# Operand order, M banks and weight-sum slabs in an eight-core attention and ternary-FFN layer

### What is the reference?

```python
q, k, v = x @ Wq.T + bq, x @ Wk.T + bk, x @ Wv.T + bv      # 16 heads of 64
q, k = exp(q - max(q)), exp(k - max(k))                    # over the head
kv, k_sum = einsum('bhsd,bhse->bhde', k, v), k.sum(axis=2)
y = einsum('bhqd,bhde->bhqe', q, kv) / (einsum('bhqd,bhd->bhq', q, k_sum) + 1e-6)[..., None]
x = layernorm(x + y @ Wo.T + bo)

Wq1 = clip(round(W1 / (mean(abs(W1)) + 1e-5)), -1, 1)      # 4096 x 1024
Wq2 = clip(round(W2 / (mean(abs(W2)) + 1e-5)), -1, 1)      # 1024 x 4096
x = layernorm(x + relu(x @ Wq1.T + b1) @ Wq2.T + b2)
```

### Which lines change?

- FFN1's operands are built in the order 0, 3, 4, 6, 1, 2, 5 (`X_ORDER`), not 0 to 6; TensorE still takes the products in the order 0 to 6. The slots in which they are built start and end earlier (the last low half in slot 13 of group 0 and slot 11 of the others, not 14), high and low transposes are issued in separate slots, and the quarters of the group after next are loaded one by one near a group's end. For group 0 the same order is threaded between the last Q unit's work.
- M's 16 pieces go through eight banks instead of four, so waits between pieces move; the low halves of M are ordered otherwise on VectorE, and O-projection waits for them piece by piece.
- Four of the 64 absolute-sum slabs move from units 3 to 6 of K and V: two into unit 2, two into unit 7.
- W2's ternary steps during FFN1 are spread with one a pair up to pair 12 or 14 of a group.

```diff
-GAM_NEAR = 14
+GAM_NEAR = 16
...
 def gam_slots():
...
-                n = 2 if 2 <= m <= 5 and slot in (3, 7) else 1
+                n = 2 if slot in ((), (4, 6), (3,), (3,), (3,), (3,), (0, 1))[m] else 1
...
 def w2_schedule():
...
-        n = 0 if P < 6 else (1 if 2 <= j <= 12 else 2)
+        n = 0 if P < 6 else (1 if j < (12 if g else 14) else 2)
...
-    mbank = (p4, p5, p6, p7)
+    def m_bank(si, k):
+
+        return PB[(((4, 0, 4, 0), (0, 4, 4, 0))[si][k // 4]) + k % 4]
...
+    X_ORDER = (0, 3, 4, 6, 1, 2, 5)
+
+    def x_pos(g, i):
+
+        return NPROD * g + X_ORDER.index(i)
...
-        return (2, 4, 6, 8, 10, 12, 13) if g == 0 else (1, 3, 5, 7, 9, 11, 13)
+        return (4, 5, 7, 9, 11, 12, 13) if g == 0 else (1, 2, 4, 6, 8, 9, 11)
...
-        return (3, 5, 7, 9, 11, 13, 14) if g == 0 else (2, 4, 6, 8, 10, 12, 14)
-
-    SUM_SLOTS = (1, 2, 4, 8)
+        return (4, 6, 8, 10, 11, 12, 13) if g == 0 else (1, 3, 5, 7, 8, 10, 11)
+
+    def sum_slots(g):
+
+        return (3, 5, 7, 9) if g == 0 else (0, 2, 4, 6)
...
         for P in range(NPAIR):
             g, j = divmod(P, NJ)
             if P == 0:
                 load_quarters(1)
-            elif j == NJ - 1 and g + 2 < NG:
-                load_quarters(g + 2)
+            elif j >= (12 if g else 14) and g + 2 < NG:
+                if j == (12 if g else 14):
+                    for b in range(2):
+                        e.wait_ge(d_x1b[b], 16 * (2 * (g + 2) + 2))
+                for i in (range(j - 12, j - 11) if g else range(2 * (j - 14), 2 * (j - 13))):
+                    load_quarter_x1(g + 2, i)
+            if g + 1 < NG and j in hi_slots(g):
+                turn_hi(g + 1, X_ORDER[hi_slots(g).index(j)])
+            if g + 1 < NG and j in lo_slots(g):
+                turn_lo(g + 1, X_ORDER[lo_slots(g).index(j)])
...
-            if g + 1 < NG and j in lo_slots(g):
-                turn_hi(g + 1, lo_slots(g).index(j))
-                turn_lo(g + 1, lo_slots(g).index(j))
...
         def merged(si, ks):
...
-                if si and k in (0, 2):
-                    e.wait_ge(v_o, 4 * (NS - 1) + k + 2)
-                if k >= 4:
+                if si == 0 and k == 4:
+                    e.wait_ge(v_qe, 6 * 2)
+                elif si == 0 and k >= 8:
+                    e.wait_ge(v_ml, n - 7)
+                elif si and k in (0, 12):
+                    e.wait_ge(v_qe, 6 * (NS + 1 + k // 12))
+                elif si and k in (4, 6):
+                    e.wait_ge(v_o, 4 * (NS - 1) + k - 2)
+                elif si and 8 <= k < 12:
                     e.wait_ge(v_ml, n - 3)
...
-                bank = mbank[k % 4]
+                bank = m_bank(si, k)
...
         def o_proj(n, r):
...
-                if n % NS == 0 and c in (0, NP - 1):
-                    e.wait_ge(v_ml, 16 * si + (14 if c == 0 and r == 0 else 16))
+                if n % NS == 0 and r == 0 and (c == 0 or c >= 5):
+                    e.wait_ge(v_ml, 16 * si + max(10, 2 * c + 2))
...
-        m_lo(0, range(16))
+        m_lo(0, range(10))
         q_norm(0, 1)
+        m_lo(0, range(10, 12))
         q_lo(0, 1)
+        m_lo(0, range(12, 16))
...
             q_c21(n)
+            if n == NS + 1:
+                q_c12(n)
+                m_lo(1, range(8, 16))
             q_bias(n, 0)
             q_max(n, 0)
-            q_c12(n)
-            if n == NS + 1:
-                m_lo(1, range(8, 16))
+            if n != NS + 1:
+                q_c12(n)
...
-            if g + 1 < NG and j in SUM_SLOTS:
-                x_operand(g + 1, (0, 1, 3, 6)[SUM_SLOTS.index(j)])
+            if g + 1 < NG and j in sum_slots(g):
+                x_operand_sum(g + 1, sum_slots(g).index(j))
             if g + 1 < NG and j in lo_slots(g):
-                x_operand(g + 1, X_LO[lo_slots(g).index(j)])
+                x_operand_lo(g + 1, X_ORDER[lo_slots(g).index(j)])
```

More of the change, by code:

```diff
@@ L545, in n_qm @@
         return 4 * n + 2 * r + min(k, 2) if n < 2 else 8 + 3 * (2 * (n - 2) + r) + k
+    X_ORDER = (0, 3, 4, 6, 1, 2, 5)
+    def x_pos(g, i):
+        return NPROD * g + X_ORDER.index(i)
     def hi_slot(g, i):
         if g == 0:
-            return {0: (xth[0], d_xh[0], 16), 4: (xsh[0], d_xs, 32), 6: (xsh[1], d_xs, 32), 1: (xth[1], d_xh[1], 16),
-                    2: (xth[0], d_xh[0], 32), 3: (xth[1], d_xh[1], 32), 5: (xth[0], d_xh[0], 48)}[i]
-        k = NPROD * (g - 1) + i
+            return {0: (xth[0], d_xh[0], 16), 3: (xth[1], d_xh[1], 16), 4: (xsh[0], d_xs, 32), 6: (xsh[1], d_xs, 32),
+                    1: (xth[0], d_xh[0], 32), 2: (xth[1], d_xh[1], 32), 5: (xsh[0], d_xh[0], 48)}[i]
+        k = x_pos(g - 1, i)
         return xth[k % 2], d_xh[k % 2], (48, 32)[k % 2] + 16 * (k // 2 + 1)
     def lo_slot(g, i):
+        k = x_pos(g, i)
         if g == 0:
-            return (xtl[0], xtl[1], xsl[0], xsl[1])[i % 4], d_xl[i % 2], 16 * (i // 2 + 1)
-        k = NPROD * (g - 1) + i
+            return (xtl[0], xtl[1], xsl[0], xsl[1])[k % 4], d_xl[k % 2], 16 * (k // 2 + 1)
+        k -= NPROD
         return xtl[k % 2], d_xl[k % 2], (64, 48)[k % 2] + 16 * (k // 2 + 1)
-    def hi_count(g, i):
-        return NPROD * g + ((0, 4, 6, 1, 2, 3, 5).index(i) if g == 0 else i) + 1
-    X_LO = (2, 4, 5, 7, 8, 9, 10)
     def hi_slots(g):
-        return (2, 4, 6, 8, 10, 12, 13) if g == 0 else (1, 3, 5, 7, 9, 11, 13)
+        return (4, 5, 7, 9, 11, 12, 13) if g == 0 else (1, 2, 4, 6, 8, 9, 11)
     def lo_slots(g):
-        return (3, 5, 7, 9, 11, 13, 14) if g == 0 else (2, 4, 6, 8, 10, 12, 14)
-    SUM_SLOTS = (1, 2, 4, 8)
+        return (4, 6, 8, 10, 11, 12, 13) if g == 0 else (1, 3, 5, 7, 8, 10, 11)
+    def sum_slots(g):
+        return (3, 5, 7, 9) if g == 0 else (0, 2, 4, 6)
     def tiles(u):
@@ L650, in turn_q, with turn_q_hi @@
         def turn_q(n, r):
-            hi, lo = q_parts(n, r)
+            turn_q_hi(n, r)
+            turn_q_lo(n, r)
+        def turn_q_hi(n, r):
             if n:
@@ L655, in turn_q, with turn_q_lo @@
             e.wait_ge(s_qh, 2 * n + r + 1)
-            e.dma_start_transpose(out=qTh[r][:], in_=hi[:]).then_inc(d_qt[r], 16)
+            e.dma_start_transpose(out=qTh[r][:], in_=q_parts(n, r)[0][:]).then_inc(d_qt[r], 16)
+        def turn_q_lo(n, r):
             e.wait_ge(v_ql, 2 * n + r + 1)
-            e.dma_start_transpose(out=qTl[r][:], in_=lo[:]).then_inc(d_qt[r], 16)
+            e.dma_start_transpose(out=qTl[r][:], in_=q_parts(n, r)[1][:]).then_inc(d_qt[r], 16)
         def load_ksrep(si):
@@ L668, in load_w1, with load_quarter_x1 @@
                         in_=w1t[j, :, :, :]).then_inc(d_w1[j // 4], 16)
-        def load_quarters(g):
-            for b in range(2):
-                e.wait_ge(d_x1b[b], 16 * (2 * g + 2))
+        def load_quarter_x1(g, i):
             if g:
@@ L676, in load_quarters @@
                 e.wait_ge(t_x, 7 * 2 * NM)
+            dh, th = divmod(i, 2)
+            t = 4 * g + 2 * th
+            e.dma_start(out=xq[i][:], in_=x1bd[t:t + 2, :, 512 * dh:512 * dh + 512].rearrange("s p d -> p s d")
+                        ).then_inc(d_xq[i], 16)
+        def load_quarters(g):
+            for b in range(2):
+                e.wait_ge(d_x1b[b], 16 * (2 * g + 2))
             for i in range(4):
[L678 to L681, removed]
+                load_quarter_x1(g, i)
         def turn_hi(g, i):
@@ L687, in turn_hi @@
                 e.wait_ge(t_p, 7 * NJ * (g - 1))
-            e.wait_ge(s_xo, hi_count(g, i))
+            e.wait_ge(s_xo, x_pos(g, i) + 1)
+            if g == 0 and i == 5:
+                e.wait_ge(sem, 32)
             e.dma_start_transpose(out=boph[g % 2][:, i, :, :], in_=slot[:]).then_inc(sem, 16)
@@ L695, in turn_lo @@
                 e.wait_ge(sem, n - 16)
-            e.wait_ge(v_xo, NPROD * g + i + 1)
+            e.wait_ge(v_xo, x_pos(g, i) + 1)
             e.dma_start_transpose(out=bopl[g % 2][:, i, :, :], in_=slot[:]).then_inc(sem, 16)
@@ L794, in sync_program @@
         for n in range(NM):
+            if n == 1:
+                turn_q_hi(0, 0)
+                load_wo(0, range(6, 7))
+                turn_q_lo(0, 0)
+                load_wo(0, range(7, 8))
             if 1 <= n < NM - 2:
                 load_x(NM + n + 2)
-            if n == 1:
-                load_wo(0, range(6, NP))
             if n == NM - 1:
@@ L801, in sync_program @@
             if n == 1:
-                turn_q(0, 0)
                 turn_q(0, 1)
@@ L806, in sync_program @@
                 turn_q(n, 0)
+                turn_hi(0, 3)
+                turn_lo(0, 0)
                 turn_hi(0, 4)
                 turn_hi(0, 6)
+                turn_hi(0, 1)
                 load_xt(n, 0)
@@ L821, in sync_program @@
                 load_wo(1, range(4))
-        turn_lo(0, 0)
-        turn_hi(0, 1)
+        turn_lo(0, 3)
+        turn_hi(0, 2)
+        turn_lo(0, 4)
         for r in range(2):
             e.wait_ge(d_qt[r], QT0 + 32 * NM)
-        for j in range(4):
+        for j in range(2):
```

(86 more changed lines are left out.)

### Where does the old version spend its time?

The page is one execution under the profiler, slowest core; times in us unless marked ns, Lnnn a source line. Parts: engine busy times, 40 slices in busy tenths (PEclk is TensorE's granted clock), DMA queues, the critical chain, the costliest instruction groups (busy, mean ns, idle before and its releaser), DMA issues.

```text
span 2914.7 us, 48941 instructions; the slowest of 8 cores (2891.2 to 2914.7 us)
## 1 busy us (share of the span) xinstructions
PE 2844.8 (98%) x17496; PEld 1641.0 (56%) x17496; DVE 2117.5 (73%) x2629; ACT 881.8 (30%) x1495; POOL 473.6 (16%) x410
## 2 busy tenths in 40 slices
PE   8999999999999999999999899999999999999998
PEld 3444444444444444447888788888854444444443
DVE  7866688988888788875666566665667777767673
ACT  4444301104333333344334334343311111111112
POOL 0001133330111101111111011111121212121120
PEclk9999999999999999999999999999999999999999
DMA  7577633355444534369768776765543333333331
GB/s 203 178 224 234 206 106 119 113 183 153 116 116 114 162 87 109 102 166 251 196 160 182 166 199 166 195 180 149 209 167 130 130 130 130 130 130 130 130 130 44
DMA packets 349420, 446.49 MB, mean 153 GB/s; under 512 B 198832, under 2 KB 264384, under 8 KB 339200
## 3 DMA queue, kind: packets, MB, share of 16 engines
q1 hardware_dynamic: 313600, 312.54, 38.9%
q0 software_dynamic: 35584, 130.84, 13.4%
HBM read 270.29 MB, written 126.89 MB: 136 GB/s over the span
## 4 chain that ended last, share of the span: by engine, by line
PE 85%; DVE 6%; DMA 3%; issue 3%; SPq 1%; ACT 1%; DVEq 0%; POOL 0%; ACTq 0%; POOLq 0%
PE p L1163 13%; PE p L1164 13%; PE p L1118 12%; PE p L1120 12%; PE p L942 8%; PE p L945 8%; PE p L944 8%; PE p L1079 1%; PE p L1083 1%; PE p L1082 1%; PE p L1084 1%; PE p L1080 1%; PE p L1081 1%; PE p L1016 1%; SPq L596 1%
## 5 line engine op out<-in xcount | busy, mean ns | idle before, releaser
L1118 PE MATMUL p<-boph,w1s 128*128 128x256 bf16 x3584 | 788.6, 273 | 20.8 <-DMA bopl<-xtl 8.9
L1120 PE MATMUL p<-bopl,w1s 128*128 128x256 f16 x3584 | 788.6, 273 | 0.0
L1118 PEld LDWEIGHTS p<-boph,w1s 128*128 128x128 fp8e4 x3584 | 351.5, 98 | 72.7 <-issue 30.6
L1120 PEld LDWEIGHTS p<-bopl,w1s 128*128 128x128 fp8e4 x3584 | 351.4, 98 | 41.0
L1163 PE MATMUL p<-w2b,fS 128*128 128x512 fp8e4 x768 | 291.1, 379 | 2.5 <-DVE rb L2274 2.5
L1164 PE MATMUL p<-w2b,lS 128*128 128x512 fp8e4 x768 | 291.1, 379 | 0.0
L1163 PE MATMUL p<-w2b,fA 128*128 128x512 fp8e4 x512 | 194.0, 379 | 0.0
L1164 PE MATMUL p<-w2b,lA 128*128 128x512 fp8e4 x512 | 194.0, 379 | 0.0
L2130 DVE TENSOR_TENSOR lA<-fA 128x2048 f16<-128x2048 f32 x48 | 139.7, 2911 | 60.2 <-DMA fA<-hd 60.2
L2130 DVE TENSOR_TENSOR lS<-fS 128x2048 f16<-128x2048 f32 x64 | 169.7, 2651 | 4.8
L945 PE MATMUL p<-wqT_,xlo 128*128 128x512 bf16 x448 | 169.8, 379 | 0.0
(11 more groups left out here) (332 smaller groups left out, 5672.4 us busy)
## 6 DMA issues: line engine op xcount, KB each, us to landing
hd<-st POOLq DMA_DIRECT2D x128, 512.0 KB, 7.4
fA<-hd SPq DMA_DIRECT2D x64, 1024.0 KB, 7.5
gsl<-w1r SPq DMA_DIRECT2D x32, 512.0 KB, 5.1
gsl<-w2r SPq DMA_DIRECT2D x32, 512.0 KB, 5.6
wsl<-w1r SPq DMA_DIRECT2D x32, 512.0 KB, 3.5
xt<-xtm SPq DMA_DIRECT2D x32, 512.0 KB, 4.0
x1bd<-x POOLq DMA_DIRECT2D x32, 512.0 KB, 3.7
xq<-x1bd SPq DMA_DIRECT2D x32, 512.0 KB, 10.2
```

Of the source, the lines that this page charges most:

```text
L1118: e.matmul(bank[:, 0:256], w1s[:, j, i, c, :], boph[g % 2][:, i, c::4, :], start=(not adds and c == 0), stop=False, skip_group_check=adds)
L1120: last = e.matmul(bank[:, 0:256], w1s[:, j, i, c, :], bopl[g % 2][:, i, c::4, :], start=False, stop=(c == 3), skip_group_check=adds)
```

### How fast was the old version?

| what | before |
|---|---|
| device time, three runs | 2908.82, 2995.24, 3142.46 us (median 2995.24) |
| the profiled execution: its time, the span of its slowest core | 2916.21 us, 2914.7 us |
| spans of the eight cores | 2891.2, 2909.3, 2894.0, 2903.9, 2909.4, 2914.7, 2891.6, 2911.1 us |
| busy on the slowest core (core 5): TensorE, VectorE, ScalarE, GpSimd | 98%, 73%, 30%, 16% |
| mean share of the DMA engines, 1310 to 1320 us and 1620 to 1630 us | 1.09, 1.15 |

### What was predicted before the run?

TensorE, busy for 98% of the slowest core's span, was taken as the bound. Terms of 10 + 3 + 5 + 5 = 23 us off 2916.21 us, rounded up for small waits, gave 2892 us, range 2868 to 2920 us.

### What happened to the run time?

Change in run time: -0.7%.

The kernel after took 2890.53 us (median), and its ratio to the kernel before is 0.993, with a 95% interval of 0.991 to 0.9949: 0.5 to 0.9% faster. In some executions of either kernel the cores of a die run at a lower granted clock (3072.46 us at 0.93 on one die of the kernel after), and the ratio leaves these out. By it the time to set beside 2890.53 us is not the listed median of 2995.24 us but 2890.53 / 0.993 = 2911 us.

What follows compares the result with a forecast made beforehand.

Steps and rivals of the forecast that it cites:

- its base: The profiled execution's 2916.21 us, from which the prediction took its summed gains to reach 2892 us.
- 10 + 3 + 5 + 5 us: Predicted gains: FFN1 group start 10, start of FFN1 3, M 5, moved slabs 5; 23 us in all.
- About 10 us at a group's start: Start of an FFN1 group: operands finished in slot 11 instead of 14 remove about 10 us of wait and slower clock.
- 3 us back at the start of FFN1: Start of FFN1: the new order may give back 3 us of the slow slices after a 5.6 us wait.
- M saves 5 us: M: waits of 3.3 and 2.6 us with lower clock make some 8 us; eight banks and earlier low halves save 5.
- The moved slabs gain 6 us, less 1 in unit 2: K and V, units 3 to 6: relieving ScalarE, for whose copy TensorE waited 4.4 us, gains 6 us, less 1.
- Slower, if the denser operand work delays VectorE in each low-half slot: FFN1: TensorE waits some 1 us in each of 49 low-half slots; about 2941 us, slower but still within 2%.
- The rule of the sum: TensorE's gaps cost their wait plus the slower clock after them; at a group start, 8.4 us waited, 10.5 us of matmuls missing.

### Why the prediction came out as it did

The main cause of the 0.7% is FFN1's operand work: groups 1 to 7 fell from 701.7 to 684.9 us in the mean of the cores, 16.8 of the 19.2 us by which the mean span fell. Two losses went. In the kernel before, SyncE issued a group's last transposes behind a W2 slab load that waited for VectorE. The last one went out only 1.5 us ahead of group 3 and then shared the DMA engines with four quarter loads and GpSimd's stores of h; on the slowest core it took 15.1 us to land and TensorE waited 8.4 us. With the transposes issued ahead of the slab loads, and nothing else changed in the kernel before, group 1 fell from 103.5 to 99.4 us, group 3 from 105.4 to 100.3 us, groups 1 to 7 by 9.4 us, and the ratio was 0.9967. Whether the quarter loads or the stores slowed the transposes was not tried. The other 7.4 us were short stops at which TensorE waited for VectorE within a pair; with the new slots and W2 plan they are gone.

The predicted 2892 us counted 24 us off the profiled execution's 2916.21 us, 0.8%; 2890.53 us and 0.7% (0.5 to 0.9%) were measured. The total came out near by luck, and the first step that failed is its base. Beside the listed median of 2995.24 us, 2892 us is a gain of 103 us or 3.4%, and the sum explains 24 of them. The other 79 us lie between that median and the profiled execution; the prediction passed over them without a reason, and the change gives none of them: like executions set side by side fell by about 20 us, from 2911 us. Then the terms. For 10 + 3 + 5 + 5 us the runs show 16.8, -3.0, 7.2 to 9.8 and -3.0 us: two had the wrong sign, two were too small, and they cancelled.

- "About 10 us at a group's start", because operands done three slots earlier no longer arrive late. The mechanism was right for the core it was read from, whose group 3 fell from 110.8 us to the 100.3 us of every core when only the transposes were issued earlier. As the whole gain of the groups it was too small: 16.8 us in the mean. The same late transposes lengthened group 1 on other cores; and the sum put at nothing the pairs that were 0.1 to 0.75 us too long in each of groups 1 to 6, where a sum, a low half and a W2 step met on VectorE. Those hardly show as idle time of TensorE, only in the lengths of the pairs. Nor was slot 11 needed for the gap: with the old slots and a clear queue the last transpose landed in 3.1 us; and with the new slots and the old queue order no wait came back.
- "3 us back at the start of FFN1": the sign was wrong. With FFN1's part of the change alone, the time from M to group 1 was 732.3 us instead of 729.3 us, a loss of 3.0 us. The wait of 5.6 us that the term was read from was for VectorE, which had itself idled 7.7 us for a store of x1 issued by GpSimd, and not for operands. The new queue also put two of the first four W1 loads behind the transposes (a part of the change that the excerpt of the diff leaves out), and the first pair waits for all four: 11.0 us on the slowest core. But that place is not the whole limit: with all four loads in front again, FFN1 began 10.2 us earlier and group 0 took 9.6 us longer, with VectorE idle 16.7 us for the store on the core looked at. So why the start lost 3.0 us is open between these two.
- "M saves 5 us": right in direction, too small. With M's four banks, its old order of low halves and the old issue order around it put back into the kernel after, M to group 1 took 733.3 us instead of 723.5 us, 9.8 us; from the kernel with FFN1's part of the change alone, 732.3 us, to the one with only the slabs put back, 725.1 us, it is 7.2 us. Of the two waits counted, the one of 2.6 us is O-projection's for a transpose of q, not for M; and the clock behind the waits makes up part of the rest: the slice of the second M has 29 matmuls at a granted clock of 0.83 with M put back, and 48 at 1.00 in the kernel after. Banks, order of low halves and issue order were not tried apart.
- "The moved slabs gain 6 us, less 1 in unit 2": the sign was wrong. They cost 3.0 us of K and V in the mean (635.7 us with them, 632.7 us with the slabs alone put back, ratio 0.9906). They did take away most of the waits in units 3 to 6 that the prediction had read, but those struck some cores only (single units of 41 to 44 us among the fifth and sixth on three cores), and the price in unit 2 is paid by nearly every core (41.7 to 45.5 us before, 44.6 to 48.7 us after): two slabs that wait for their loads stand ahead of ScalarE's halves of V's weights, and on the core looked at those came 5.2 us later.
- "Slower, if the denser operand work delays VectorE in each low-half slot": the reverse happened. The new slots part the sums from the low halves, and the pairs became even at 6.11 us.

The rule of the sum, that a wait of 8.4 us costs more than itself, held: behind it 18 matmuls of FFN1 followed each other at 0.213 us, where the even pace is 10 us / 94 = 0.106 us, and then the pace was even again. The Trainium skill, "TensorE: Matmul & The Clock Gate", Part 1, section "What's actually happening", names two states of TensorE's clock, 1.2 and 2.4 GHz; the trace agrees, as the spacing doubles and the granted clock of that slice, which holds both spacings, is 0.65.

### What carries over to other kernels?

When TensorE waits for a DMA that is normally quick, look first at what stands ahead of it in its issuing queue. Here a load that waited for VectorE held back the transposes behind it, and moving one block brought 9.4 of the 16.8 us that the whole new schedule brought. Then look at what it meets once it is issued: a transpose that landed in 3.1 us when issued early took up to 15.1 us beside other transfers. A diff that moves some issues forward moves others back, so list both before adding up gains. And read a small periodic loss from the lengths of equal steps, since hardly any of it need show as idle time.

### What did the runs show that was not expected?

VectorE slowed TensorE by 0.1 to 0.75 us a pair with next to no idle time on record. With only the transposes moved in the kernel before, TensorE's recorded waits in groups 1 to 7 came to 1.1 us on core 3, while these groups took 692.2 us and not 684.9 us. The lost time is in the starts of the matmuls: 35 of them come late, by 7.6 us together, and 33 of these come 0.15 us after VectorE has read out a PSUM tile. A record of a matmul lasts 273 ns at a pace of 106 ns, so records overlap: a start that comes 0.39 us late shows as a wait of only 0.23 us, and many shorter ones show as none.
